# Joining an expert's second layer with the next expert's first layer in a fused attention and mixture-of-experts kernel

**Profiler page.** How to read it: one execution, slowest core, us unless ns; L and a number is a source line. 1 busy time by engine, 2 the same in 40 slices (tenths; PEclk the granted TensorE clock), 3 DMA queues, 4 the chain that set the end, 5 groups by cost and what they waited for, 6 DMA issues and landing times.

```text
span 268.9 us, 4865 instructions
## 1 busy us (share of the span) xinstructions
PE 220.7 (82%) x1679; PEld 118.7 (44%) x1682; DVE 171.6 (64%) x510; ACT 136.3 (51%) x278; POOL 130.0 (48%) x222
## 2 busy tenths in 40 slices
PE   5988878485689998999898899989998995895352
PEld 1545432131254654656464546456564641363022
DVE  6683989356328867786777777767967695112043
ACT  4253403263356766736575574666665556548020
POOL 7008427789372628431630344062413416888824
PEclk9999999689759999999999999999999999689655
DMA  6069901125900202295223307941410002111105
GB/s 184 16 156 229 278 3 51 41 89 145 263 5 5 78 4 78 67 227 150 73 88 97 95 5 169 227 118 24 137 41 3 1 3 56 35 43 39 27 0 158
DMA packets 29786, 23.59 MB, mean 88 GB/s; under 512 B 3121, under 2 KB 26050, under 8 KB 29762
## 3 DMA queue, kind: packets, MB, share of 16 engines
q1 hardware_dynamic: 28704, 21.20, 30.1%
q0 software_dynamic: 1024, 2.07, 2.7%
q10 hardware_dynamic: 34, 0.01, 0.0%
HBM read 12.09 MB, written 4.72 MB: 63 GB/s over the span
## 4 chain that ended last, share of the span: by engine, by line
PE 50%; DVE 18%; POOL 10%; issue 9%; DMA 7%; ACT 3%; SPq 2%; POOLq 0%; DVEq 0%; ACTq 0%
PE o_bank L887 10%; PE s_bank L860 8%; PE mi_bank L932 6%; DVE s_bank L1172 6%; PE mi_bank L942 5%; PE s_bank L823 5%; PE mi_bank L754 4%; POOL xn L524 4%; DMA slot_sb<-slot_rows 3%; PE s_bank L837 3%; DVE mx L1176 2%; POOL slot_rows L516 2%; DMA stack<-parts 2%; PE mi_bank L920 2%; POOL probs L557 2%
## 5 line engine op out<-in xcount | busy, mean ns | idle before, releaser
L688 ACT ACTIVATE probs<-s_bank 128x512 f32<-128x512 f32 x160 | 87.2, 600 | 49.0 <-PE s_bank L860 48.9
L1172 DVE CUSTOM_DVE_ANT_0 s_bank<-s_bank,causal 128x384 f32<-128x384 f32 (+1 forms) x128 | 78.0, 644 | 40.5 <-PE s_bank L823 39.4
L557 POOL TENSOR_SCALAR_AFFINE_SELECT probs<-probs 128x512 f32<-128x512 f32 x64 | 40.0, 637 | 87.3 <-ACT probs L688 87.2
L823 PE MATMUL s_bank<-stack 64*128 64x512 bf16 (+3 forms) x256 | 54.3, 307 | 3.9 <-DVE mx L1172 2.3
L860 PE MATMUL s_bank<-stack 64*128 64x128 bf16 (+3 forms) x256 | 48.5, 312 | 2.4 <-ACT probs L688 2.0
L887 PE MATMUL o_bank<-probs,v_aug 128*9 128x256 f32 (+3 forms) x512 | 43.9, 462 | 6.7 <-POOL probs L557 4.2
L1176 DVE TENSOR_REDUCE mx<-s_bank 128x2 f32<-128x512 f32 (+1 forms) x64 | 32.7, 553 | 0.3
L860 PEld LDWEIGHTS s_bank<-stack 64*128 64x128 bf16 x256 | 15.0, 96 | 32.1 <-ACT probs L688 19.0
L932 PE MATMUL mi_bank<-slot_xT,w_sb 128*128 128x160 f32 x128 | 22.6, 311 | 7.2 <-DVE onorm L1189 2.8
L823 PEld LDWEIGHTS s_bank<-stack 64*128 64x128 bf16 x256 | 19.4, 95 | 14.2 <-DVE mx L1172 7.5
L887 PEld LDWEIGHTS o_bank<-probs,v_aug 128*9 128x9 f32 x512 | 11.3, 93 | 31.4 <-issue 25.2
(11 more groups left out here) (132 smaller groups left out, 274.7 us busy)
## 6 DMA issues: line engine op xcount, KB each, us to landing
w_sb<-in_L_ffn_w SPq DMA_DIRECT2D x32, 256.0 KB, 3.5
stack<-parts SPq DMA_DIRECT2D x24, 256.0 KB, 4.3
slot_rows<-slot_sb SPq DMA_DIRECT2D x1, 1280.0 KB, 6.9
result_rows<-slot_sb SPq DMA_DIRECT2D x5, 256.0 KB, 2.3
x_sb<-in_L_attn_x SPq DMA_DIRECT2D x4, 256.0 KB, 4.8
stack<-mx_rows SPq DMA_DIRECT2D x64, 3.0 KB
out<-w_sb SPq DMA_DIRECT2D x3, 256.0 KB, 2.9
slot_rows<-xn,idx POOLq DMA_INDIRECT x16, 2.2
```

Of the source, the lines that this page charges most:

```text
L557: nc.gpsimd.affine_select(out=v, in_=v, compare_op=ALU.is_ge, fill=0.0, base=0, pattern=[[0, G], [1, P]], channel_multiplier=-1).then_inc( ...
L688: nc.scalar.activation(probs[:, k % 2, S2_ITEMS[at], :], s2_bank[n % S2_BANKS][:, :], ACT.Exp, scale=SCALE).then_inc(s2_free, 1)
L823: mm = nc.tensor.matmul(pt[:, j * w:(j + 1) * w] if len(blocks) > 1 else pt[:, 0:w], stack[rows, b, g * GP + j, 0, qt * P:(qt + 1) * P], s ...
L1172: nc.vector.tensor_tensor_reduce(bank, bank, causal[:, S - w:S], 1.0, NEG, ALU.add, ALU.max, mx[:, k % 2, half, j, qt:qt + 1]).then_inc(s1 ...
```

**Starting point.**

| | before |
|---|---|
| time, median of 3 runs | 268.14 us (267.55 to 270.93) |
| profiled execution, own time | 270.62 us |
| its span | 268.9 us, mean granted TensorE clock 0.922 |
| busy: PE, PEld | 220.7 us (82%), 118.7 us (44%) |
| busy: DVE, ACT, POOL | 171.6, 136.3, 130.0 us (64%, 51%, 48%) |
| chain that ended last | PE 50%, DVE 18%, POOL 10%, issue 9%, DMA 7%, ACT 3% |
| PE's waits ahead of the first layer (L932), 80 to 216 us | on onorm L1189 2.8 us, on rest L1061 2.6, on slot_sb L1249 1.9 |

**Reference program.**

```python
xn = layernorm(x)
# s: attention of xn, 16 heads, causal; each head's weights are
#    resid_gain * softmax + skip_gain * eye - centre_gain * uniform; then @ cproj_w
logits = tokens @ gate_w.T                     # tokens: xn as 2048 x 128
probs = softmax(logits); expert_idx = argmax(probs)
dispatch = einsum('tec,td->ecd', sec_mask, tokens)       # 16 x 160 x 128
h = relu(einsum('ecd,edh->ech', dispatch, w1))           # first layer
expert_out = einsum('ech,ehd->ecd', h, w2)               # second layer
ans = einsum('tec,ecd->td', combine_weights, expert_out)
return x + s * silu(ans)
```

**Patch.** The tasks `hid`, `res` and `resT` get other places in the list. Before, first layer and second layer of an expert stood in turns of their own, three of them per stage (turns 1, 3 and 4). Now a block holds the second layer of expert e - 1, and then the two halves of the first layer of expert e; two blocks per stage in stages 3 to 7 (turns 1 and 3), then three blocks in two stages. The places of a few tasks as (stage, turn):

| | before | after |
|---|---|---|
| hid 0, res 0 | (2,3), (2,4) | (2,3), (3,1) |
| hid 5, res 5 | (5,4), (6,1) | (5,1), (5,3) |
| hid 10, res 10 | (9,1), (9,3) | (7,3), (8,3) |
| hid 15, res 15 | (12,3), (12,4) | (11,1), (11,3) |
| resT 0, 1, 2, 3, 4 | (5,1), (7,1), (9,1), (11,1), (13,1) | (5,1), (6,4), (8,1), (10,1), (12,1) |
| gather 0 and 1 ... gather 14 and 15 | (13,4) ... (15,1) | (12,3) ... (14,0) |
| gate of batches 0, 1, 2, 3 | (14,2), (14,4), (15,1), (15,3) | (13,1), (13,3), (14,0), (14,2) |

```diff
-    ffn = [(stage, turn) for stage in range(2, K) for turn in (1, 3, 4)][1:]
+    ffn = [(2, 3)] + [(stage, turn) for stage in range(3, 8) for turn in (1, 3)]
+    ffn += [(8, 3), (9, 1), (9, 3), (10, 3), (11, 1), (11, 3)]
     turned = 0
     for e in range(E):
-        place("hid", (e, 0), *ffn[2 * e])
-        place("hid", (e, 1), *ffn[2 * e])
-        place("res", e, *ffn[2 * e + 1])
+        if e:
+            place("res", e - 1, *ffn[e])
+        place("hid", (e, 0), *ffn[e])
+        place("hid", (e, 1), *ffn[e])
         while turned < SB // 4 and (turned + 1) * 4 * P <= (e + 1) * CAP:
-            stage, turn = ffn[2 * e + 1]
-            place("resT", turned, stage + turn // 4, 1 if turn == 4 else 4)
+            stage, turn = ffn[e + 1]
+            place("resT", turned, stage + turn // 3, 1 if turn == 3 else 4)
             turned += 1
-    stage, turn = ffn[2 * E - 1]
+    stage, turn = ffn[E]
+    place("res", E - 1, stage, turn)
     first = (stage + 1) * ROUNDS + turn
     for t in range(NT):
         place("gather", t, 0, first + t // 2)
```

**Forecast.** TensorE was taken to bound the expert layers. The end at 251.5 against 256.2 us, less new waits (3 us, partly offset) and possibly late weights, gave a net gain of about 2.5 of 268.14 us: 265.6 us, range 261.5 to 270.5.

**Outcome.** Change in run time: +3.7%.

| | before | after |
|---|---|---|
| time, median | 267.95 us (267.55 to 270.93) | 278.74 us (277.44 to 284.75) |
| ratio after to before | | 1.037 (95% interval 1.032 to 1.043) |
| profiled execution, own time; span | 270.62; 268.9 us | 279.35; 277.6 us |
| busy: PE, DVE, ACT, POOL | 220.7, 171.6, 136.3, 130.0 us | 223.9, 172.6, 137.8, 128.7 us |

The change made the kernel 10.8 us slower, far outside the stated range.

What follows compares the result with a forecast made beforehand.

Steps and rivals of the forecast that it cites:

- The kernel is bound by TensorE where the expert layers run, and moving them forward lengthens some stages and shortens others.: Expert layers: no matrix work removed; at 2.7 us of PE per expert, groups 3 to 11 lengthen, 12 and 13 shorten.
- New waits of 3 us, since each block takes three banks out of two, less some of the waits on the shared banks.: First layer's second half waits for DVE, 0.1 to 0.3 us for fifteen blocks; some of 2.8 us of onorm waits go.
- expert 5's weights: Weights issued behind the 1.5 MB of parts may land 1 to 2 us late.
- The first gather near 214 us, 11 us earlier.: At group 12, turn 3, POOL should reach its first gather near 214 us, against 225.25 us before.
- The gathers hold up the split of group 15's maxima, on which TensorE waits.: In groups 12 and 13 POOL's gathers and masks, 6.6 + 18.8 us, precede the split PE awaits at group 14, turn 1.
- Behind the split 1.5 + 10 + 0.6 us to the last mask.: At the end: split 1.5 us, some 16 exponentials of 0.6 us, and a mask, ending at 251.5 us.
- the gain of 4.7 us forecast at the end: The last mask was to end at 251.5 us against 256.2, with most of the 11 us given back.
- The strongest way to a slower kernel: waits in every block and a late split, 272 us.: Every block waits 0.6 us and the late split holds PE: about 272 us; slower by over 2% given 0.08.

Runs made afterwards that it cites:

- gathers thinned out: The changed kernel with one gather per turn from stage 12, turn 3 to stage 14, turn 0, then two per turn: 271.65 us, ratio 1.012.
- only joined: The changed kernel at the old pace and with old gathers, second layer of e - 1 joined to first layer of e: 278.02 us, ratio 1.031.

**Why the prediction was wrong.**

The change took the kernel from 267.95 to 278.74 us, where 265.6 us (261.5 to 270.5) was forecast. The main cause is the new placing of the experts' layers: with the blocks alone, gathers and gates at their old places, the kernel took 278.25 us; with the earlier gathers alone, on the old placing and reading rows that nothing had to be awaited for, 267.86 us against 268.06. Before, every stage from 3 to 12 carried 1.5 experts, in pieces of about 1.3 us on TensorE, and a plain stage such as stage 6 took 10.7 us with TensorE busy for 10.4 and VectorE for 8.8. Now stages have two experts, one and a half, one, or none, and each block is twice as long. Both cost. With the same places but the two halves of a block one turn apart, stages 2 to 12 took 140.0 us against 135.2 before; with the blocks joined, 143.9, of which about 1.5 are a fall of the granted clock. In the joined kernel the same matmuls on the score banks (the banks that both kinds of attention scores and their mask are written to) held TensorE for 45.7 us in stages 2 to 11, against 39.8 before and 40.2 unjoined. (These are single profiles; the unjoined kernel's time was 1.7% above the one before, 0.6% to 2.9%.)

Point by point:

- *The kernel is bound by TensorE where the expert layers run, and moving them forward lengthens some stages and shortens others.* This is the step that failed. It read a busy share of ten tenths as a fixed amount of work, so that moved work would cancel out, and put this term at nothing. Work of 4.0 us moved from stage 12 into stages 2 to 11; these grew by 10.2 us, and stage 12, with nothing but attention left, shrank by only 1.5 us with the old gathers (12.41 to 10.87, VectorE busy for 9.63). Two things were left out. A stage gives back less than it pays: in the evenly placed kernel, taking 13.1 us of TensorE work away gave 6.3 us back, and adding 17.3 us cost 16.8. And TensorE's busy time depends on the order: of the 9.6 us by which it grew in stages 2 to 11 (114.3 to 123.9), 5.7 are the same 361 matmuls on the score banks, which overlap less. By those two rates alone, 8.1 us of layers that came into some stages and 8.1 that left others would cost about 4.0 us (an estimate from the rates), where stages 2 to 12 lost 8.7 with the blocks alone. A fall of TensorE's granted clock in stage 8 or 9 is about 1.5 us of the rest.
- *New waits of 3 us, since each block takes three banks out of two, less some of the waits on the shared banks.* The place was wrong. Ahead of the first layer the waits fell from 7.2 us to 0.1, more than the part of 2.8 us that was counted, and TensorE did not wait for expert 5's weights either. In their stead it waited for row maxima, 8 us in all, in turns 0 and 1, behind the turns without a block; over stages 2 to 11 its idle time grew only from 8.4 to 9.1 us. What grew is its busy time. VectorE has idled during a block of 2.6 us (1.68 us around one, against 0.78 us around a half block), is then behind, and TensorE's scores by query wait for it and run alone, no longer beside the scores by key: this chain is read from the timeline. A run bears it out in part: with the second block of each stage moved from turn 3 to turn 4 the waits on row maxima fell from 6.8 to 1.5 us, the time on the score banks from 45.7 to 41.9 us and the kernel's from 278.25 to 273.21 us. How much of the 5.0 us is the placing stays open: of the difference between the two profiles 1.5 us are a fall of the clock, and 2.4 us the first part of the kernel, before the layers begin.
- *Joining as such.* Beyond the banks it wasn't priced. Joined at the old pace the kernel was 3.1% slower than before (2.1% to 4.1%), with 1.1 to 1.7 us more in four of the five stages that got two experts, 2.8 in the fifth, at a lower clock, and nothing less in those that got one. Not joined, at the new pace, it was 1.7% slower. How much of the loss is the length of a block and how much the uneven load per stage is settled only roughly: from the rates of 0.97 and 0.48, a second layer (1.3 us) moved between five pairs of stages would cost an estimated 5 x 1.3 x 0.49 = 3.2 us, and the joined kernel lost 8.6 us in stages 2 to 11.
- *The first gather near 214 us, 11 us earlier.* It started at 220.08, 5.2 us earlier; counted from the start of stage 2, which came 2.9 us earlier in this execution, it is 2.2 us earlier and 9.0 us behind the forecast, because the stages ahead had grown by 10 us.
- *The gathers hold up the split of group 15's maxima, on which TensorE waits.* This was right. The split (GpSimd cuts the row maxima into parts that TensorE turns) was put 25.4 us behind the first gather and ended 25.3 us behind it, at 245.35 us; TensorE stood for 9.82 us. With seven gathers ahead of it in place of fourteen the wait was 3.4 us and the kernel took 271.65 us.
- *Behind the split 1.5 + 10 + 0.6 us to the last mask.* It took 19 us (245.35 to 264.31). The step counted only ScalarE's exponentials; TensorE was busy for 17.3 of the 18.8 us from 245.5 to 264.3, with the attention's projections of three batches among them and a mean granted clock of 0.74. With it the gain of 4.7 us forecast at the end became about zero: 8.2 us more in stage 13, 7.9 us less behind it.
- *The strongest way to a slower kernel: waits in every block and a late split, 272 us.* The late split came, with 9.82 us. The waits in every block did not; a larger loss came from the order of the scores and the uneven stages. Its 272 us lies nearer to the measured 278.74 than the forecast does, but by luck as far as the blocks go. The chance of 0.08 given to slower was too small for a change that shifts work between stages in which two engines are nearly full.

The Trainium skill, in "Perfetto Trace Analysis", section "Optimization Strategy", says that where the most-contended engine changes over time, interleaving the regimes may help. This case fits that from the other side: with the expert layers spread less evenly over the attention's stages, and in longer blocks, stages 2 to 12 took 143.9 us in place of 135.2. The same section says that consistent bubbles can mean too few buffers. The gaps of 0.26 to 1.13 us ahead of the scores by query, 17 times in stages 2 to 12, may be of that kind, since three banks are all that lies between TensorE and VectorE there. No run here added a bank, so this isn't shown.

**What to carry to other kernels.**

Before moving work between stages, read the second-busiest engine of each stage as well. Where it is as near to the first as here (8.8 against 10.4 us), a stage that gives work away may shorten by half of it or less, and an even spread of small pieces was worth more than an earlier finish. Look too at what the busiest engine runs side by side: here the same matmuls took 5.7 us more of it once their order had been disturbed. A long wait is not a loss by itself: here one of 11 us cost nothing, because the engine that caused it did work there which would have held the end up later, and with seven of its gathers moved behind the awaited work the changed kernel went from 278.74 to 271.65 us.

**What the runs showed of the hardware.**

- TensorE's granted clock can fall in a stage in which it has hardly paused. With the blocks alone stage 8 took 14.35 us at a mean granted clock of 0.88, and the same stage at 1.00, after the change, 12.80; there the fall came in stage 9, 15.17 us at 0.89 against 13.67. The longest waits shown in these stages are under 1 us. A fall to 1.2 GHz in one such stage thus cost 1.5 us. Such a fall came in stage 8 or 9 of the four profiled kernels in which joined blocks stand in turn 3 (the changed kernel, with the blocks alone, with the gathers thinned out, only joined), and in stages 3 to 12 of none of the others. Stage 8, first with the blocks alone, then after the change (columns: stretch in us, length, busy PE, PEld, DVE, ACT, POOL, mean granted clock, DMA share, GB/s), stands below. "TensorE: Matmul & The Clock Gate" of the Trainium skill, section "A second HAM failure mode: psum-queue depth-cycling", describes such falls from short idle times between groups of matmuls. The falls here came in stages with gaps of up to 0.8 us. But the two kernels compared above have the same blocks and the same gaps in stages 8 and 9, and the clock fell in stage 8 of one and in stage 9 of the other, so it isn't shown that the gaps are the cause.

```profile
165.44:179.79 14.35, 13.32 (x101) 6.88 (x100) 10.17 (x29) 6.96 (x14) 4.04 (x10) 0.88 0.72 165
```
```profile
162.99:175.79 12.80, 11.77 (x100) 6.44 (x99) 10.11 (x28) 6.96 (x14) 4.04 (x10) 1.00 0.68 143
```

- After standing still for 9.82 us TensorE worked at half the clock: in the stretch of 240 to 250 us after the change the mean granted clock was 0.50, and 24 matmuls of L890 took 2.75 us where the same 24 take 1.48 at 259.50 us, at a granted clock of 1.00.
- An indirect DMA of 128 rows occupies GpSimd's stream for 1.02 us plus 0.30 us before the next, and other work of that engine waits in line behind it.
